# A strided convolution on TensorE: two taps' weights met by one block of columns

### What does this kernel compute?

```python
CONVS = [(128, 10, 5)] + [(128, 3, 2)] * 4 + [(128, 2, 2)] * 2
for w, g, b, s in zip(conv_ws, ln_gs, ln_bs, strides):
    h = _conv1d(h, w, s)                       # y[n] = sum over k of w[:, :, k] . h[:, 2 n + k]
    h = jnp.swapaxes(h, -2, -1)
    h = _fp32_layernorm(h, g, b)
    h = jnp.swapaxes(h, -2, -1)
    h = jax.nn.gelu(h, approximate=False)
```

### Which lines change?

The weights of layers 1 to 4 are laid out in `wt` in the order tap 1, tap 2, tap 0, so that taps 2 and 0 lie side by side; for that the one load becomes three, and VectorE waits for all three. In `products` the middle taps of all the group's blocks come first, then tap 0 of the first block. Then each block that serves as tap 2 of output block t is met with tap 2's weights for block t, and, where the same columns are tap 0 of output block t + 1, with tap 0's weights for it too, in one product of 256 columns that writes the columns of both output blocks. Where they aren't the same, two products are made. Only the first product of a group starts the bank's accumulation. The layer 0 product, where there is one, stands behind the middle taps.

```diff
--- before.py
+++ after.py
@@ -133,7 +133,10 @@
-            sp.dma_start(T["wt"][:, :, :], io["conv_w"]).then_inc(S["wt_loaded"], 16)
+            wt, w = (v.rearrange("p (l k) c -> p l k c", k=3) for v in (T["wt"][:, 0:12, :], io["conv_w"][:, 0:12, :]))
+            sp.dma_start(wt[:, :, 0:2, :], w[:, :, 1:3, :]).then_inc(S["wt_loaded"], 16)
+            sp.dma_start(wt[:, :, 2, :], w[:, :, 0, :]).then_inc(S["wt_loaded"], 16)
+            sp.dma_start(T["wt"][:, 12:16, :], io["conv_w"][:, 12:16, :]).then_inc(S["wt_loaded"], 16)
@@ -193,7 +196,7 @@
-            dve.wait_ge(S["wt_loaded"], 16)
+            dve.wait_ge(S["wt_loaded"], 16 * 3)
@@ -282,13 +285,27 @@
     def products(pe, e, in_the_middle=None):
         layer, half, bank, _, _, _ = e
         src = lbuf[INPUT_OF[layer]]
-        for t, m in enumerate(out_blocks(layer, half)):
-            if t == 2 and in_the_middle:
-                in_the_middle()
-            for k in range(3):
-                at = tap(layer, m, k)
-                mm = pe.matmul(psY[bank][:, t * C:(t + 1) * C], src[:, at:at + P],
-                               T["wt"][:, 3 * (layer - 1) + k, :], start=(k == 0), stop=(k == 2))
+
+
+        blocks = out_blocks(layer, half)
+        n, weights = len(blocks), T["wt"][:, 3 * (layer - 1):3 * layer, :].rearrange("p k c -> p (k c)")
+        for t, m in enumerate(blocks):
+            at = tap(layer, m, 1)
+            pe.matmul(psY[bank][:, t * C:(t + 1) * C], src[:, at:at + P], weights[:, 0:C], start=(t == 0), stop=False)
+        if in_the_middle:
+            in_the_middle()
+        at = tap(layer, blocks[0], 0)
+        pe.matmul(psY[bank][:, 0:C], src[:, at:at + P], weights[:, 2 * C:3 * C], start=False, stop=False)
+        for t, m in enumerate(blocks):
+            at = tap(layer, m, 2)
+            wide = t + 1 < n and tap(layer, blocks[t + 1], 0) == at
+            end = t + 2 if wide else t + 1
+            mm = pe.matmul(psY[bank][:, t * C:end * C], src[:, at:at + P], weights[:, C:(1 + end - t) * C],
+                           start=False, stop=(t + 1 == n))
+            if t + 1 < n and not wide:
+                at = tap(layer, blocks[t + 1], 0)
+                mm = pe.matmul(psY[bank][:, (t + 1) * C:(t + 2) * C], src[:, at:at + P], weights[:, 2 * C:3 * C],
+                               start=False, stop=False)
         mm.then_inc(S["conv_done"], 1)
```

### What does the profiler show before the change?

How to read it: one execution, slowest core, us unless ns; L and a number is a source line. 1 busy time by engine, 2 the same in 40 slices (tenths; PEclk the granted TensorE clock), 3 DMA queues, 4 the chain that set the end, 5 groups by cost and what they waited for, 6 DMA issues and landing times. The chain is left out here.

```text
span 2407.2 us, 45725 instructions
## 1 busy us (share of the span) xinstructions
PE 2186.4 (91%) x16643; PEld 2013.0 (84%) x16643; DVE 1359.7 (56%) x3616; ACT 1141.2 (47%) x2203; POOL 861.3 (36%) x760
## 2 busy tenths in 40 slices
PE   2999999999999999999999995978697899969988
PEld 1999999999999999999999884978465567759988
DVE  4676667667667667667667652422486365542222
ACT  1655565555555565565555541322243465542320
POOL 4444555555555555554554531101330000000000
PEclk9999999999999999999999996999799899989989
DMA  5700000000000000000000202656000010109966
GB/s 159 238 4 4 5 4 4 6 8 4 8 6 4 8 6 4 8 6 4 9 4 1 65 1 73 186 162 181 20 20 1 26 52 39 52 39 326 332 202 223
DMA packets 101336, 150.65 MB, mean 63 GB/s; under 512 B 14692, under 2 KB 79118, under 8 KB 100364
## 3 DMA queue, kind: packets, MB, share of 16 engines
q1 hardware_dynamic: 77580, 118.36, 15.6%
q10 hardware_dynamic: 17984, 20.30, 2.6%
q0 software_dynamic: 5568, 9.27, 1.3%
HBM read 102.32 MB, written 45.50 MB: 61 GB/s over the span
## 5 line engine op out<-in xcount | busy, mean ns | idle before, releaser
L290 PE MATMUL banks<-t_wt,t_l 128*128 128x128 f32 x8508 | 1045.5, 277 | 4.1 <-ACT t_l L367 2.9
L290 PEld LDWEIGHTS banks<-t_wt,t_l 128*128 128x128 f32 x8508 | 1014.9, 193 | 19.5 <-ACT t_l L367 4.1
L466 POOL TENSOR_TENSOR t_rstd<-t_var,t_minus_half 128x4 f32<-128x4 f32 (+1 forms) x379 | 367.0, 968 | 640.1 <-DVE t_var L395 638.7
L349 ACT ACTIVATE t_sq<-banks 128x512 f32<-128x512 f32 (+1 forms) x379 | 216.0, 570 | 523.2 <-PE banks L290 521.3
L403 DVE TENSOR_TENSOR t_yn<-banks,t_rstd 128x512 f32<-128x512 f32 (+1 forms) x379 | 249.1, 657 | 366.2 <-POOL t_rstd L466 364.4
L383 ACT ACTIVATE t_l<-banks,t_cols 128x512 f32<-128x512 f32 x376 | 286.6, 777 | 79.4 <-PE banks L339 76.6
L472 POOL TENSOR_TENSOR t_zrstd<-t_zvar,t_minus_half 128x8 f32<-128x8 f32 x188 | 307.6, 1637 | 25.4 <-DVE t_zvar L430 25.4
L392 DVE TENSOR_REDUCE t_ss<-t_sq 128x4 f32<-128x512 f32 (+1 forms) x379 | 244.7, 646 | 88.8 <-ACT t_sq L349 83.3
L367 ACT ACTIVATE t_l<-banks,t_cols 128x512 f32<-128x512 f32 (+1 forms) x381 | 284.8, 748 | 12.6 <-PE banks L299 7.8
L299 PE MATMUL banks<-t_ident,t_yn 128*128 128x128 f32 x1426 | 220.1, 274 | 13.1 <-DVE t_yn L403 11.9
L299 PEld LDWEIGHTS banks<-t_ident,t_yn 128*128 128x128 f32 x1426 | 173.4, 142 | 27.2 <-DVE t_yn L403 14.9
(11 more groups left out here) (324 smaller groups left out, 3305.5 us busy)
## 6 DMA issues: line engine op xcount, KB each, us to landing
t_w<-in_w SPq DMA_DIRECT2D x64, 480.0 KB
t_w<-in_w SPq DMA_DIRECT2D x27, 576.0 KB, 5.7
ect<-t_ECT SPq DMA_DIRECT2D x16, 750.0 KB, 3.2
t_l<-in_w1a SPq DMA_DIRECT2D x27, 384.0 KB, 5.3
sorted_by_expert<-t_h SPq DMA_DIRECT2D x4, 2400.0 KB, 11.0
routed_by_expert<-t_h SPq DMA_DIRECT2D x4, 2400.0 KB, 17.4
t_ectb<-ect ACTq DMA_DIRECT2D x5, 1500.0 KB, 7.9
t_w1x<-in_w1x SPq DMA_DIRECT2D x64, 97.5 KB
```

Of the source, the lines that this page charges most:

```text
L290: mm = pe.matmul(psY[bank][:, t * C:(t + 1) * C], src[:, at:at + P], T["wt"][:, 3 * (layer - 1) + k, :], start=(k == 0), stop=(k == 2))
L349: act.activation(T["sq"][:, par, 0:n], psY[bank][:, 0:n], ACT.Square).then_inc(S["squared"], 1)
L466: pool.tensor_tensor(T["rstd"][:, par, 0:n], T["var"][:, par, 0:n], T["minus_half"][:, 0:n], ALU.pow)\
```

### What were the times without the change?

| | |
|---|---|
| median of 3 runs | 2412.24 us (2410.5 to 2412.98) |
| the profiled execution | 2409.08 us, span 2407.2 us |
| TensorE busy | 2186.4 us, 91% |
| weight loads busy | 2013.0 us, 84% |
| VectorE, ScalarE, GpSimd busy | 56%, 47%, 36% |
| the passes of `products` (line 290) | 8508, from 59 to 1471 us |
| granted TensorE clock, mean | 0.963 |

### Faster or slower?

Change in run time: -0.38%.

The changed kernel takes 2401.3 us (median of 7 runs, 2398.3 to 2405.85) where the kernel before takes 2412.78 (7 runs): a ratio of 0.9962, 95% interval 0.9951 to 0.9973, which is 6.5 to 11.8 us less. The forecast was 2398.7, a gain of 13.5. The profiled executions differ by 7.3 us: 2401.78 against 2409.08. So the direction is right, and the gain by the ratio, 9.2 us, is about two thirds of what the sum gave. The profile says where the rest went.

A forecast was written before the change was run, and what follows sets the result against it. TensorE's issue of products was taken to bound the convolution loop. Gross gain 15.1 us less 1.6 given back is 13.5, from the median 2412.24 to 2398.7 us; range 2393.5 to 2405, forecast 85%.

The forecast's parts named there:

- The price of a wide pass: Convolution loop: 256 streamed columns cost 215.5 to 216.0 ns against 223.4 for two narrow passes; 7.6 ns saved.
- The gross gain: Convolution products, loop and tail: 1984 passes gone at 7.6 ns each, 15.1 us, from 5.2 to 17.9.
- The count: Convolution products: 42 wide passes per chunk over 47 chunks, 1974, and 10 in the tail: 1984 passes and loads gone.
- The order, the moved layer 0 product and the start: Layer 0 product 0.45 us earlier in groups 5 to 7, three loads for one: cost 0, loads at worst +3 us.
- What is given back: Loop places where TensorE already waits or is not the bound: 1.6 us of the gain goes into waits.
- the 0.2 before 200 us: First chunks, where TensorE is busy 122 of 130 us: 0.2 us of the gain given back.
- the 0.6 in the stretch behind it: 200 to 1320 us: 12 places, state outputs and token turns late behind VectorE, give back 0.6 us at 0.046 each.
- the 0.8 of the last chunks: Last three chunks, where the chain of batches 6 and 7 is last: 0.8 of 1.0 us given back.
- the first part: What bounds the kernel: TensorE's stream of products paces the loop from 200 to 1320 us, busy over 99%.
- rival 2: Convolution products: each wide pass pays 5 ns at its border; gain only 3.6 us, 2408.6, no measurable change; 9%.
- Rival 1: Convolution products: weight loads are the bound, so 1984 loads gone save 221.6 us, giving 2190.6; 3%.
- Rival 3: Layer 0 product comes before ScalarE's GELU two tiles back is done; TensorE waits, 23 us lost, 2421.7; 3%.

The follow-up runs named there:

- the short root: GpSimd's root of layers 1 to 4 replaced by multiplying two constants: 2377.6 us in the kernel before, 2362.21 in the changed kernel.
- the narrow kernel: The changed kernel with every wide product made as two narrow ones, new order and three loads kept: 2409.12 us, 0.9994 of the kernel before.
- VectorE's wait filled: The changed kernel with VectorE's patch work of groups 1, 6 and 7 put ahead of `normalise`: 2374.43 us, 0.9844 of the kernel before.
- the move alone: The kernel before with VectorE's patch work of groups 1, 6 and 7 put ahead of `normalise`: 2391.37 us, ratio 0.9913.

### Why was the prediction right, and where it was wrong?

**The price of a wide pass** held: 215 ns in the trace, to within 2, against 215.5 to 216.0, and 0.316 us a chunk against 0.319 where nothing else is in the way. The gross gain of 15.1 us is borne out by the chunks; over the whole program it is 15.4 in the medians with the short root and 12.8 in the profiled pair.

**The count** held: 1984 passes, all of the wide form.

**The order, the moved layer 0 product and the start** were costed at nothing, and the narrow kernel shows nothing (0.9994, 0.9982 to 1.0006).

**What is given back** was the step that failed. I put 1.6 us on it; 15.1 less the measured 7.3 to 11.5 is 4 to 8 us. In the profiled pair the 0.2 before 200 us is 1.6 (ahead of chunk 6, 0.34 gained of 1.9), the 0.6 in the stretch behind it is 6.7 (5.4 of 12.1), and the 0.8 of the last chunks does not show (1.6 gained behind chunk 44, where about 1.0 was to be had). I had let each late place give back the gain of one group, 0.046 us; the turn alone came 0.53 us late in the chunk shown. The mistake stands in the first part: "no other engine over 56%", with VectorE busy for 131 of 200 us, was read as room. An engine with an in-order queue that waits in each group for an answer from a second engine has no room in that wait. Busy and waiting for GpSimd together, VectorE was taken for over 90% of the loop, and was behind TensorE in four groups of five. I looked at who made TensorE wait (3.5 us for the largest), and at the turn that was small because TensorE came just in time there, as at 862.27 us. The row that would have told me, VectorE's own waits, I had not asked for.
The Trainium skill (Perfetto Trace Analysis, Identifying the Most-Contended Engine) uses occupancy to identify the bottleneck engine, with VectorE judged by its own. Here VectorE, occupied for some 66% of the loop, still held TensorE up; occupancy alone does not show that, and the measurement decides.

That the time fell inside the stated range is in part luck: its upper end had been drawn towards rival 2, a cost at the border of a wide pass, and not for a loss to VectorE.

**Rival 1**, the loads as the bound, is dead: 1984 loads fewer, which at 111.7 ns are 221.6 us, and 11.5 us gained. **Rival 2**, 5 ns at the border of each wide pass, is not seen at 215 ns a pass; its gain of 3.6 us lies under the 6.5 to 11.8 measured. **Rival 3** did not happen: no layer 0 product waits between 200 and 1320 us.

What stays open is how the 7.3 us of the profiled pair, the 9.2 us of the ratio and the 11.5 us of the medians divide into spread of the runs (about 7 us from lowest to highest) and gain; the chunk counts are of one execution each, though the pairs agree among themselves.

**The better version.** The changed kernel with VectorE's wait filled takes 2374.43 us, 0.9844 of the kernel before, and beats both. By the medians on that chip, its two parts together bring 36 us, where the changed kernel alone brings 7 and the move alone 19.

### What carries over to other kernels?

Price a wider product from the rows of other widths in the same trace: the step follows the streamed columns once these outlast the weight load, so merging two products of 128 fp32 columns saves 7 to 8 ns for each wide pass here, and not a load's 112. Before a saving on a full engine is booked in full, add up, for each other engine in the loop, its busy time and its waits for partners other than the full engine: if that sum is near the whole (92% here), the two bound the loop together, and part of the saving is lost at the places where the full engine needs a result of the other. Work that an in-order engine does behind such a wait is better put into it.

### What did the runs show that I had not expected?

TensorE was busy 99% of the loop at a granted clock of 1.00, with some 6 us of waits listed in 1120, and still 38 chunks became 6.1 us shorter when only VectorE's order was changed (1114.20 to 1108.08), and 10.2 us when only GpSimd's root was (to 1103.98); in the first chunks another nine to ten came off. The list of waits understates a late partner, since a pass is counted busy until its result has arrived (277 ns in the mean, where the next one starts after 112): the product at line 542 came 0.53 us late, and 0.37 of that is shown as idle.
